# Decay differences head by head on GpSimd with their upper bound in the same instruction, and quantised rows without clamps

## The edit

Three things change. GpSimd now takes a piece of decay differences in 16 instructions of one head each, 128 x 64, with the token's sum as a scalar operand and the cut at 0 as second operation, behind one product of two columns into a new tile; the cut on VectorE goes. The clamps of the quantised rows go, and with them the scaling of a column by dim ** -0.5, which is taken into the variance ahead of the inverse root; two SCALAR_TENSOR_TENSOR on columns become TENSOR_SCALAR with two scalar operands. And the order lists of all engines are drawn anew; `xs` 0, `soft_a` and `conv` 0, which stood as "E" steps in the round before, now stand as "M" steps at the start of their own, and `requant` 1 of GpSimd moves from "R" to "L". Of the lists only their ends are shown.

```diff
 PE_BODY = (
-    [("R", "turn_in", 0), ("M", "xs", 1), ("R", "score", 0), ("M", "xs", 2), ("R", "score", 1),
...
-     ("M", "sum", 0), ("M", "out", 1), ("E", "xT", 0), ("E", "bcdt", 0), ("R", "ffn_out", 1), ("E", "xs", 0)])
+    [("M", "xs", 0), ("R", "turn_in", 0), ("M", "xs", 1), ("R", "score", 0), ("R", "score", 1), ("M", "xs", 2),
...
+     ("R", "ffn_in", 1), ("E", "xT", 0), ("M", "out", 0), ("M", "sum", 0), ("M", "out", 1), ("E", "bcdt", 0),
+     ("R", "ffn_out", 1)])
...
 ACT_BODY = (
-    [("R", "turn_in", 0), ("M", "conv", 1), ("M", "soft_b", 0), ("W", "prep", 7), ("W", "prep", 3),
...
-     ("R", "ffn_out", 1), ("E", "soft_a", 0), ("E", "conv", 0)])
+    [("M", "soft_a", 0), ("R", "turn_in", 0), ("M", "conv", 0), ("M", "silu", 0), ("M", "conv", 1),
...
+     ("R", "requant", 1), ("R", "ffn_out", 1)])
...
+        first = sb("first", [P, 1])
...
-        arg_ready = sig("arg_ready", NPIECE)
...
-                    chain.link(v.scalar_tensor_tensor(out=mt[:, 1, :], in0=mv[:, :, 0], scalar=-1.0, in1=mt[:, 2, :], op0=ALU.mult,
-                                                      op1=ALU.mult))
+                    for t in range(NT):
+                        last = v.tensor_scalar(mt[:, 1, t:t + 1], mv[:, t, 0:1], mt[:, 2, t:t + 1], -1.0, ALU.mult, ALU.mult)
+                    chain.link(last)
...
-                if step == "arg":
-                    wait(dve, diff_ready, b, n + 1)
-                    v.tensor_scalar(lring[:, n % NR, :], lring[:, n % NR, :], 0.0, None, ALU.min
-                                    ).then_inc(arg_ready.sem, 1)
...
-            def scale_of(b, t, amax, r, dim, weight, ready, chain):
+            def scale_of(b, t, amax, r, weight, ready, chain):
 
                 col = lambda n: pt[:, n, t:t + 1]
-                chain.link(v.tensor_scalar(col(r), col(r), dim ** -0.5, None, ALU.mult))
                 chain.link(v.tensor_scalar(col(r + 2), amax, col(r), 1e-5, ALU.mult, ALU.max))
                 chain.link(v.reciprocal(col(r + 4), col(r + 2)))
-                v.scalar_tensor_tensor(out=col(r + 1), in0=col(r), scalar=127.0, in1=col(r + 4), op0=ALU.mult,
-                                       op1=ALU.mult).then_inc(ready.sem, 1)
+                v.tensor_scalar(col(r + 1), col(r), col(r + 4), 127.0, ALU.mult, ALU.mult).then_inc(ready.sem, 1)
                 chain.link(v.tensor_scalar(col(r + 3), col(r + 2), wmean[:, weight:weight + 1], None, ALU.mult))
...
-                    v.tensor_scalar(pt[:, 2, t:t + 1], mvp[:, t, 1:2], 1.0 + EPS_Q, EPS * EPS_Q, ALU.mult,
+                    v.tensor_scalar(pt[:, 2, t:t + 1], mvp[:, t, 1:2], H * (1.0 + EPS_Q), H * EPS * EPS_Q, ALU.mult,
                                     ALU.add).then_inc(f_var.sem, 1)
                 if step == "quant_b":
                     if t:
...
                         wait(dve, g_sq, b - 1)
                     v.tensor_scalar(xc[:, :], x2[:, t, :], mvp[:, t, 0:1], None, ALU.subtract).then_inc(xc_ready.sem, 1)
                     wait(dve, xc_ready, b, t + 1)
-                    v.tensor_reduce(pt[:, 4, t:t + 1], xc[:, :], AX.X, ALU.max, apply_absolute_value=True)
+                    chain.link(v.tensor_reduce(pt[:, 4, t:t + 1], xc[:, :], AX.X, ALU.max, apply_absolute_value=True))
                     wait(dve, f_rstd, b, t + 1)
-                    scale_of(b, t, pt[:, 4, t:t + 1], 8, H, 0, f_scale, chain)
+                    scale_of(b, t, pt[:, 4, t:t + 1], 8, 0, f_scale, chain)
                 if step == "quant_c":
                     wait(dve, f_magic, b, t + 1)
-                    chain.link(v.tensor_scalar(xc[:, :], xc[:, :], MAGIC + 127.0, MAGIC - 128.0, ALU.min, ALU.max))
                     if t:
                         R.wait_filled(dve, b, ("qb", t - 1))
                     else:
...
                     v.tensor_reduce(pt[:, 14, t:t + 1], parts[:, t, 0, :], AX.X, ALU.add).then_inc(g_sum.sem, 1)
                     chain.link(v.tensor_reduce(pt[:, 13, t:t + 1], parts[:, t, 1, :], AX.X, ALU.max))
                     wait(dve, g_sum, b, t + 1)
-                    v.tensor_scalar(pt[:, 15, t:t + 1], pt[:, 14, t:t + 1], 1.0 / INNER, EPS_Q, ALU.mult,
+                    v.tensor_scalar(pt[:, 15, t:t + 1], pt[:, 14, t:t + 1], 1.0, INNER * EPS_Q, ALU.mult,
                                     ALU.add).then_inc(g_var.sem, 1)
                 if step == "requant_b":
                     wait(dve, g_rrms, b, t + 1)
-                    scale_of(b, t, pt[:, 13, t:t + 1], 16, INNER, 1, g_scale, chain)
+                    scale_of(b, t, pt[:, 13, t:t + 1], 16, 1, g_scale, chain)
                 if step == "requant_c":
                     for n in range(2):
                         c = slice(1024 * n, 1024 * n + 1024)
                         wait(dve, g_magic, b, 2 * t + n + 1)
-                        chain.link(v.tensor_scalar(hb[:, c], hb[:, c], MAGIC + 127.0, MAGIC - 128.0, ALU.min, ALU.max))
                         if n == 0:
                             R.wait_filled(dve, b if t else b - 1, ("q2", t - 1 if t else NT - 1, 1))
                         v.tensor_scalar(q2[:, c], hb[:, c], MAGIC, None, ALU.subtract).then_inc(q2_ready.sem, 1)
...
             def exp_piece(b, k):
-                wait(act, arg_ready, b, k + 1)
+                wait(act, diff_ready, b, k + 1)
                 t = lring[:, k % NR, :]
                 a_.activation(t, t, ACT.Exp).then_inc(exp_ready.sem, 1)
...
                     a, g, j = n % NT, n // NT, n % NR
                     wait(pool, piece_loaded[j], b, 2 * (n // NR + 1))
                     M.wait_drained(pool, b, "tokc")
-                    t = lring[:, j, :].rearrange("p (h l) -> p h l", h=HG)
-                    g_.tensor_tensor(t, t, tokc[:, a, HG * g:HG * g + HG].unsqueeze(2).to_broadcast([P, HG, CH]),
-                                     ALU.subtract).then_inc(diff_ready.sem, 1)
+                    g_.tensor_tensor(first[:, :], minus_half[:, :], minus_half[:, :], ALU.mult)
+                    for h in range(HG):
+                        t = lring[:, j, CH * h:CH * h + CH]
+                        last = g_.tensor_scalar(t, t, tokc[:, a, HG * g + h:HG * g + h + 1], 0.0, ALU.subtract, ALU.min)
+                    last.then_inc(diff_ready.sem, 1)
                     wait(pool, diff_ready, b, n + 1)
                 if step == "xdec":
```

## What the kernel has to compute

```
# mixer, per head and chunk of 64 tokens
dt    = softplus(dt + dt_bias);  dA = dt * (-exp(A_log))          # dA < 0
Lmat  = exp(segsum(dA))     # exp(cum[l] - cum[s]) for l >= s, 0 above the diagonal
Y_diag = einsum('bclhn,bcshn,bhcls,bcshp->bclhp', C, B, Lmat, X)
...
# feed-forward, both linear layers
def simple_rms_norm(x, dim):
    rms = sqrt(mean(x * x, -1) + 1e-6);  return x / rms * dim ** -0.5
def activation_quant(x):
    scale = 127.0 / clip(max(abs(x), -1), 1e-5)
    return clip(round(x * scale), -128, 127) / scale
def weight_quant(w): return sign(w) * mean(abs(w))
h = gelu(bit_linear(x, w1, b1, 512));  out = bit_linear(h, w2, b2, 2048)
```

## Baseline

| | |
|---|---|
| median of three runs | 1109.81 us |
| the profiled execution: time, span | 1109.52 us, 1107.8 us |
| granted TensorE clock, mean | 0.908 |
| TensorE matmul busy | 904.6 us (82%) |
| VectorE busy | 795.0 us (72%), 1611 instructions |
| ScalarE busy | 712.6 us (64%) |
| GpSimd busy | 377.9 us (34%), 306 instructions |
| clamp of a quantised row, 128x512 (L1151) | x16, 6.8 us, 424 ns each |
| column scaled by a constant (L1108) | x32, 4.7 us, 146 ns each |
| column operation with an operand and a constant, SCALAR_TENSOR_TENSOR (L1111) | x32, 19.6 us, 612 ns each |
| column times column (L1109, L1113) | x32 each, 214 and 202 ns |

### Profiler output for the unedited kernel

One profiled execution on the slowest core, in us unless ns is written; L12 is line 12 of the kernel. 1 busy time (PEld: TensorE's weight loads), 2 busy tenths in 40 slices (PEclk: granted clock), 3 DMA queues, 4 the chain that ended last, 5 costly groups with the idle time before them and its releaser, 6 DMA issues. The chain is left out here.

```text
span 1107.8 us, 19855 instructions
## 1 busy us (share of the span) xinstructions
PE 904.6 (82%) x6786; PEld 619.2 (56%) x6786; DVE 795.0 (72%) x1611; ACT 712.6 (64%) x1498; POOL 377.9 (34%) x306
## 2 busy tenths in 40 slices
PE   5754899599987999599976999679995999878836
PEld 3643587356764587346754577435773467544512
DVE  3886387876778587876779687876788777784255
ACT  1765178845877578845867478755877459765545
POOL 7346204640345104640253303640245303650010
PEclk9987899989988999799987999879996999889567
DMA  8456122200330031200330023110311002310000
GB/s 281 114 174 207 51 66 53 58 30 29 79 78 28 22 105 43 57 30 32 79 77 20 30 70 78 39 48 31 79 50 47 29 30 60 77 57 22 1 1 20
DMA packets 30822, 68.62 MB, mean 62 GB/s; under 512 B 5888, under 2 KB 10496, under 8 KB 30592
## 3 DMA queue, kind: packets, MB, share of 16 engines
q1 hardware_dynamic: 30720, 67.29, 21.3%
HBM read 62.56 MB, written 4.72 MB: 61 GB/s over the span
## 5 line engine op out<-in xcount | busy, mean ns | idle before, releaser
L696 PE MATMUL psM<-xT,winT 128*128 128x256 f32 (+1 forms) x1152 | 264.4, 384 | 12.5 <-DVE xs L950 5.6
L1449 POOL TENSOR_TENSOR lring<-lring,tokc 128x1024 f32<-128x1024 f32 x64 | 130.1, 2032 | 351.1 <-DMA lring<-cum_rows 308.4
L696 PEld LDWEIGHTS psM<-xT,winT 128*128 128x128 f32 (+1 forms) x1152 | 211.6, 188 | 54.0 <-issue 8.9
L1347 ACT ACTIVATE prob<-psR,nb 128x128 f32<-128x128 f32 (+1 forms) x256 | 104.4, 423 | 39.0 <-DVE nb L1208 37.1
L811 PE MATMUL psM<-woutT,gs 128*128 128x512 f32 x256 | 115.2, 603 | 1.1 <-DVE wmean L930 0.7
L734 PE MATMUL psM<-xbd,lring 128*64 128x32 f32 x2048 | 76.7, 231 | 27.8 <-DVE lring L961 25.4
L961 DVE TENSOR_TENSOR lring<-lring,gramd 128x1024 f32<-128x1024 f32 x64 | 92.2, 1443 | 3.8 <-ACT lring L1331 3.6
L734 PEld LDWEIGHTS psM<-xbd,lring 128*64 128x64 f32 x2048 | 73.2, 148 | 35.8 <-issue 20.2
L950 DVE SCALAR_TENSOR_TENSOR xs<-psM,vec,xs 128x255 f32<-128x255 f32 (+2 forms) x192 | 82.7, 476 | 4.0 <-ACT xs L1267 1.0
L1062 DVE TENSOR_SCALAR lring<-lring 128x1024 f32<-128x1024 f32 x64 | 49.5, 774 | 48.3 <-POOL lring L1449 48.3
L1331 ACT ACTIVATE lring<-lring 128x1024 f32<-128x1024 f32 x64 | 67.2, 1061 | 24.8 <-DVE lring L1062 24.3
(11 more groups left out here) (182 smaller groups left out, 1854.2 us busy)
## 6 DMA issues: line engine op xcount, KB each, us to landing
lring<-cum_rows SPq DMA_DIRECT2D x128, 256.0 KB, 4.6
x_in<-in_x_dram SPq DMA_DIRECT2D x8, 512.0 KB, 3.7
winT<-in_winT_dram SPq DMA_DIRECT2D x8, 512.0 KB, 8.5
cx<-in_ctx_dram SPq DMA_DIRECT2D x8, 512.0 KB, 3.8
kq<-in_ctxT_dram SPq DMA_DIRECT2D x8, 512.0 KB, 3.7
out_dram<-ot SPq DMA_DIRECT2D x16, 256.0 KB, 2.2
hb<-in_w1T_dram SPq DMA_DIRECT2D x8, 256.0 KB, 7.3
att<-in_w1T_dram SPq DMA_DIRECT2D x8, 256.0 KB, 6.6
```

Source lines behind the costliest of these rows:

```text
L696: ins = pe.matmul(ps[0:n, T * j:T * j + T], winT[:, k, c0:c0 + n], xT[:, k, :], start=(k == 0), stop=(k == KH - 1))
L1347: i = a_.activation(prob[:, h % 2, P * t:P * t + P * (t + 1)], ps[:, P * t:P * t + P * (t + 1)], ACT.Exp, bias=nb[:, h, t:t + 1], scale=1. ...
L1449: g_.tensor_tensor(t, t, tokc[:, a, HG * g:HG * g + HG].unsqueeze(2).to_broadcast([P, HG, CH]), ALU.subtract).then_inc(diff_ready.sem, 1)
```

## Timing with the edit

Change in run time: +13.9%.

The changed kernel took 1266.16 us, the median of four runs (1265.52 to 1266.32), beside 1110.95 us for the kernel before: ratio 1.139, 95% interval 1.136 to 1.142. The profiled execution has a span of 1264.5 us, with a mean granted TensorE clock of 0.857 (0.908 before).

A forecast was written before the change was run, and what follows sets the result against it. TensorE was taken to bound the kernel. From 1109.8 us, 16 us (2 us in each of eight batches) and 2 us more in the last batch were subtracted, giving 1092 us, range 1072 to 1118.

The forecast's parts named there:

- TensorE bounds a steady batch, and the waits for the quantised rows are its longest: Steady stretch: TensorE busy 123.8 of 140 us; its long waits end with quantised rows `q` (6.6 us) and `qb` (4.0 us).
- 16 + 2 = 18 us: TensorE's waits for `qb` and `q`: 2 us saved in each of eight batches, 2 more in the last.
- the 4.4 us of shortened steps in a batch: Quantiser steps, two row tiles: 1.0 us ahead of `qb` and 1.2 us ahead of `q` per row tile, perhaps half reaching TensorE.
- VectorE's pass over the decay pieces is off the path: VectorE loses 64 passes of 774 ns, 49.5 of 96 us removed; most of the 96 us counted as off the path.
- GpSimd takes a piece in 2.5 to 3.9 us: Decay piece as 16 small operations and a column, at 150 to 236 ns each, replacing one operation of 2.03 us.
- The span of 30 to 120 us more for GpSimd: Added GpSimd work over the whole kernel from the longer decay pieces.
- the way from a landed piece to its exponential, put at 3.2 us: Landed decay piece to exponential: from 2.03 + 0.77 us to about 3.2 us, no shorter.
- An engine that is a third busy has room: GpSimd, with 30 to 120 us more in all, would be a third busy.
- The strongest way to the other side: GpSimd pieces of 4 us or more; TensorE waits 2 us more per batch than the quantiser returns: 1125 us; slower 0.21.
- The new lists count as nothing: Redrawn orders of all engines, with `xs` 0 and its convolution in their own batch: no effect on the time.

## Afterwards

### Why the prediction was wrong

It forecast 1092 us, in the range 1072 to 1118, with 0.66 for faster. The time is 1266 us.

- **TensorE bounds a steady batch, and the waits for the quantised rows are its longest.** Right for the kernel before. Without clamps and with the shorter column operations alone, it went from 1112.8 to 1088.0 us (ratio 0.978). The sum had said 16 + 2 = 18 us; measured were 24.7 us. Half of the 4.4 us of shortened steps in a batch was assumed to reach TensorE; a batch became 2.7 us shorter. The 4.4 us counted one clamp of 0.69 us for each row tile ahead of the second product, where there are two (32 clamps for 16 row tiles), which is part of the difference at most. In the kernel after TensorE no longer bounds the batch: it is busy 118 of 149 us.
- **VectorE's pass over the decay pieces is off the path.** Right. With the changed quantised rows, one wide GpSimd instruction a piece and the old lists, the kernel took 1088.0 us with that pass and 1086.8 us without it.
- **GpSimd takes a piece in 2.5 to 3.9 us.** This is the step that failed. The price was taken from a 236 ns select of 64 elements, on the same engine but another operation. The subtraction with bound took 552 ns on average, 16 of them and the leading product 8.55 us a piece in place of 2.03. The span of 30 to 120 us more for GpSimd became 415 us more, and the way from a landed piece to its exponential, put at 3.2 us and so no term of the sum, took over 8.5 us. A kernel with another form of GpSimd instruction in each of the eight pieces shows why: about 290 ns for each instruction and 3.3 ns for each element of the two-operation form (both estimates from two widths, 504 ns at 64 elements and 3702 ns at 1024), against 2.0 us for the one wide subtraction of 1024 elements. In that kernel sixteen took 7.6 us; the leading product adds 0.2 us, and some 0.8 us (an estimate) are instructions that took longer beside VectorE's.
- **An engine that is a third busy has room.** This followed the wrong size and failed with it. GpSimd's work in a batch went from 44 to 96 us, nearly all of it inside the part of the batch in which pieces, `xdec`, gates and sums follow each other in one list. From the first piece to the last one's end it took 62.0 us before, of which GpSimd was busy 35.3 us, and 85.2 us after, of which it was busy 82.4 us; the 63 us from there to the next batch's first piece did not move. The average over the batch hid this: in the other part the engine waits for the start of the next batch, a time that it can't use for pieces.
- **The strongest way to the other side was 4 us or more a piece, ending at 1125 us.** The mechanism was the right one and its size far off: with pieces of 5.5 us on average (the kernel with eight forms, executed once) it took 1139 us, and with 8.55 us 1266 us, against 1127 us with one wide instruction a piece, all three with the new lists. The loss is not in proportion to the piece: GpSimd's gaps among the pieces took up most of the first 3.5 us (29.0 us more work made that stretch 2.4 us longer), and the next 3 us had no gap left to go into.
- **The new lists count as nothing.** Wrong, both ways. With wide pieces they cost 40 us (1127.2 us against 1086.8 us with the old lists), with the sixteen-instruction pieces they win 85 us (1266.2 us against 1351.3 us). With long pieces the gain in a steady batch lies mostly in the stretch of the pieces, 85.2 us in place of 92.1 us; with wide ones 2.5 us are lost there and 3.5 us in the rest of the batch. Which entries of the lists do it, and whether `xs` 0 and its convolution are among them, was not taken apart.

The main cause of the 155 us lost: the GpSimd form of the decay difference, 8.55 us a piece instead of 2.03 us, fills GpSimd in the stretch of the pieces (82.4 of 85.2 us) and makes each batch longer. Put alone into the kernel before it gives 1360.6 us (ratio 1.223). With the wide instruction put back in the kernel after, the bound left out, it took 1127.2 us, so 139 of the 155 us go with the form. The new lists soften what it costs. The quantised rows return 24.7 us in the kernel before, and with the long pieces and the old lists 9 us (1360.6 to 1351.3 us).

### What to carry to other kernels

Price an instruction on GpSimd by a row of the same operation at two widths, never by a relative: here cutting one 1024-wide operation in sixteen added 3.9 us by itself, and the subtraction with bound took 3.7 us over 1024 elements where the subtraction alone took 2.0 us. Before work is moved to an engine with a low average, look at when in the batch that engine must do it; its room is the room in that stretch. And judge an order of work with the durations that it will meet: of the two orders here, the one that won 6% with pieces of 8.5 us lost 3.7% with pieces of 2 us.

### What the hardware showed beside that

VectorE stood behind GpSimd in two-input operations. In the kernel before, one product over a decay piece began while a wide GpSimd subtraction ran (timeline, start us, us):

```profile
420.56 1.98 POOL L1449 TENSOR_TENSOR lring<-lring,tokc 128x1024 f32<-128x1024 f32 x1 [0.23 <-POOL xdec L1466]
420.82 2.81 DVE L961 TENSOR_TENSOR lring<-lring,gramd 128x1024 f32<-128x1024 f32 x1
```

It took 2.81 us where the median is 1.22 us, and ended about 1.1 us after the GpSimd instruction. A column operation shows the same: SCALAR_TENSOR_TENSOR on 128 x 1 took 159 to 1879 ns in the kernel before, and the longest began just behind a wide GpSimd subtraction of 1.90 us and ended with it. The form with two scalar operands that the change puts in its place took 212 to 216 ns in all of its 32 uses, with the quantised rows changed alone.

In the kernel after the product took at most 1.51 us, and its mean fell from 1443 to 1264 ns, although GpSimd was busier. There it is GpSimd that takes longer:

```profile
627.55 2.94 POOL L1439 TENSOR_SCALAR lring<-lring,tokc 128x64 f32<-128x64 f32 x4
627.96 1.23 DVE L956 TENSOR_TENSOR lring<-lring,gramd 128x1024 f32<-128x1024 f32 x1 [1.17 <-ACT lring L1319]
```

Four subtractions take 2.94 us beside the product, where sixteen take 7.54 us in the shortest piece, 0.47 us each. Over all pieces of the kernel after the sixteen took 7.5 to 9.5 us, on average 535.1 / 64 = 8.4 us, so some 0.8 us a piece (an estimate: the average less the 7.6 us of the kernel with eight forms), 6 us of the 85.2 us stretch, is time that GpSimd's instructions lost beside VectorE's. In the kernel before they lost 0.13 us a piece (1.90 us at least, 2.03 us on average). So contention between the two is a part of the loss, on GpSimd's side and not on VectorE's; no run took it away alone. That GpSimd's instructions are short now is not shown to be what frees VectorE: in the kernel with eight forms a product once began 2.2 us into a GpSimd instruction of 3.63 us and was not held up:

```profile
110.46 3.63 POOL L1446 TENSOR_SCALAR lring<-lring 128x1024 f32<-128x1024 f32 x1
112.66 1.23 DVE L956 TENSOR_TENSOR lring<-lring,gramd 128x1024 f32<-128x1024 f32 x1 [4.49 <-ACT lring L1319]
```

The Trainium skill, "SBUF — State Buffer", section "Who interferes with whom", says that a VectorE instruction with two SBUF inputs contends with a GpSimd instruction that reads SBUF, that the pair of ports which they share is an exclusive lock, and that the order of issue decides who is held up. The first pair of rows, with VectorE held up, and the second, with GpSimd held up, agree; in the third, where the GpSimd instruction reads SBUF too, neither took longer than usual, and why stays open.

The granted TensorE clock fell as TensorE waited more: 0.93 in a steady batch before, with 16.2 us idle, 0.86 after, with 30.6 us idle. Nearly the same number of matmuls took 118.5 us instead of 108.8 us, so some 10 of the 24 us that a batch lost show up as busy TensorE time. In the stretch of the pieces the clock went from 0.86 to 0.80, with TensorE busy 59.0 of 85.2 us and so not the engine that set the length. In the rest of the batch it went from 1.00 (2.4 GHz) to 0.95, and the rest stayed at 63 us.
